# GpSimd waits until every issued gather is described at each third gather only

## The chip, the cores and the metric

The kernel runs on all 8 cores of one Trainium2 chip. Each core works on two images of its own and two neighbouring ones that the recurrent layer needs; the cores don't talk to each other. The metric is device microseconds of the slowest core, as a median of several executions. TensorE, VectorE, ScalarE, GpSimd and SyncE run side by side and are ordered by semaphores alone.

## What is computed

The reference puts four layers on a batch of 16 images with 64 channels and 56 x 56 pixels, each behind a group normalization and each added to its input:

```python
x = x + _L0_conv_ref(_gn(x), ...)   # attention of every pixel on every pixel
x = x + _L1_conv_ref(_gn(x), ...)   # deformable convolution, 3 x 3 taps
x = x + _L2_conv_ref(_gn(x), ...)   # diagonal LSTM, both directions
x = x + _L3_conv_ref(_gn(x), ...)   # adaptive deformable convolution, 3 x 3 taps
return x
```

The second and the fourth matter here. For each pixel and each of nine taps they compute a position between pixels, fetch the four pixels around it (64 channels each), weigh them, and apply a 64 x 64 matrix per tap:

```python
sampled = (hh * hw)[:, None] * gather(y0, x0) + (hh * lw)[:, None] * gather(y0, x0 + 1) + (lh * hw)[:, None] * gather(y0 + 1, x0) + (lh * lw)[:, None] * gather(y0 + 1, x0 + 1)
sampled = sampled * mask[:, None]
return jnp.einsum('nckhw,ock->nohw', sampled, wk)
```

## The kernel before

Two images lie on the 128 partitions at a time (a pair). The deformable layers are built by one function, `sampled_layer`, called twice: with the prefix `b_` for the first two layers together (two pairs per core) and with `d_` for the last (one pair). A pair is worked in 7 chunks (NCH) of 448 pixels of both images, a chunk in 7 tiles (TPC) of 128 pixels.

The pixels stand in a table in device memory, whose row holds a pixel and its neighbours. For a tile and a tap k, GpSimd issues one gather (L444): an indirect DMA that fetches for each of 128 partitions one stretch of 256 floats, by an index in `IU`. Nine gathers fill one of four buffers of `GB` (`b_gathered`, `d_gathered` in the profile). GpSimd writes the descriptors of a gather itself; when that is done, the gather is "described", and `described` counts one up (the argument `engine_sem`). When the data has landed, `gathered[g]` counts up by 16.

GpSimd's stream in these layers is gathers and waits, in the order of the code:

```python
wait_apart(pool, samples_ready, c * TPC + t + 1 - BACK[t] + TPC)
for k in range(TAPS):

    wait_apart(pool, described, (c * TPC + t) * TAPS + k + TAPS)
    n = (j * TPC + TILES[t]) * TAPS + k
    ix = IU[:, n:n + 1]
    pool.indirect_dma_start(GB[:, g, k, :], None, tables[m],
                            bass.IndirectOffsetOnAxis(ap=ix, axis=0),
                            engine_sem=described).then_inc(gathered[g], 16)
```

`wait_apart` is a wait on a semaphore followed by an instruction that does nothing, so that the wait isn't joined to the instruction behind it. Per tile GpSimd first waits until the buffer was emptied (`samples_ready`, 3, 4 or 7 tiles back, by `BACK`), per chunk until the indices are there (`coords_ready`), per pair until the table is written (`table_written`). Ahead of each gather it waits until all issued ones are described.

Behind a tile's gathers VectorE weighs the corners (`weigh_corners`, L949, which waits on `gathered`), adds columns (`add_columns`, L956) and rows (`add_rows`, L966). TensorE turns the samples (`turn_samples`, L601), ScalarE copies them out of PSUM (`evict_samples`, L753), and twice per chunk TensorE applies the taps (`apply_taps`, L611).

There are three stages with gathers. In the first, pair 0 is sampled while TensorE, ScalarE and VectorE also do the attention of pair 1: its steps are dealt out over the first 42 of 49 tiles (L554 scores, L739 and L744 relu and square, L1048 squares on VectorE, L573 sums of values). In its last 7 tiles the table of pair 1 is built. In the second stage pair 1 is sampled alone. After the LSTM, the third stage samples the last layer.

Of the kernel before, what the change touches and what calls it, by code (L numbers as in the profile page):

```python
# [32 lines left out]
TAPS = 9  # L33
TPC = 2 * CH // P
# [26 lines left out]
def wait_apart(eng, sem, value):  # L61

    eng.wait_ge(sem, value)
    eng.nop(nofuse=True)  # L64
# [77 lines left out]
def sampled_layer(nc, sem, PS, K, tag, x, xin, hs, out, tables, groups, taps, adaptive, pairs, att=None, out_stats=None):  # L142
# [5 lines left out]
    with ExitStack() as ctx:  # L148
# [3 lines left out]
        def sm(name):  # L152
            return sem(tag + name)
# [33 lines left out]
        described = sm("described")  # L187
# [77 lines left out]
        def rounds(eng, prepare, body):  # L265


            if att:
                body(0, None, None, None)
                body(1, 0, 1, (0, 0))  # L270
                body(None, 1, NCH + 1, None)
            else:
                prepare(0, 0)
                body(None, 0, 1, None)
# [126 lines left out]
        @block.gpsimd  # L401
        def _(pool):
            pool.memset(OW[:, :, :], 0.0).then_inc(zeroed, 1)
            pool.memset(OB[:, :], 0.0).then_inc(zeroed, 1)
            if att:
                pool.memset(WV[:, :], 0.0).then_inc(zeroed, 1)
            pool.memset(OM[:, :], 0.0).then_inc(zeroed, 1)
            pool.memset(GP[:, :], 0.0).then_inc(zeroed, 1)

            pool.sem_inc(g_ready, 1)  # L410
            pool.sem_inc(y_ready, 1)
            pool.sem_inc(y_stored, 1)
            pool.sem_inc(samples_ready, TPC)
            pool.sem_inc(samplesT_mm, 2)
            pool.sem_inc(samplesT_ready, 1)
            pool.sem_inc(conv_done, 1)
            pool.sem_inc(coords_ready, 1)
            pool.sem_inc(omT_mm, 1)
            pool.sem_inc(weighed, 1)
            pool.sem_inc(described, TAPS)  # L420
            if att:
                pool.sem_inc(relu_done, 1)
                pool.sem_inc(sum_done, A_BUFS)
                pool.sem_inc(xin_ready, 1)

            def body(i, m, q, nxt):
                if m is None:
                    return

                wait_apart(pool, table_written, m + 1)  # L430
                for j in range(NCH):
                    c = m * NCH + j

                    wait_apart(pool, coords_ready, q + j + 1)
                    for t in range(TPC):
                        g = t % G_BUFS

                        wait_apart(pool, samples_ready, c * TPC + t + 1 - BACK[t] + TPC)
                        for k in range(TAPS):

                            wait_apart(pool, described, (c * TPC + t) * TAPS + k + TAPS)
                            n = (j * TPC + TILES[t]) * TAPS + k
                            ix = IU[:, n:n + 1]
                            pool.indirect_dma_start(GB[:, g, k, :], None, tables[m],  # L444
                                                    bass.IndirectOffsetOnAxis(ap=ix, axis=0),
                                                    engine_sem=described).then_inc(gathered[g], 16)

            rounds(pool, lambda m, q: None, body)

        @block.tensor  # L450
# [1144 lines left out]
```

## Time and profile before

| | |
|---|---|
| median of 3 executions | 3311.28 us (3269.96 to 3319.5) |
| the profiled execution | 3269.96 us, span 3268.2 us on the slowest core |
| TensorE busy | 53% of the span |
| VectorE busy | 45% |
| GpSimd busy | 42% |
| ScalarE busy | 27% |
| gathers | 882 (`b_`) and 441 (`d_`), 868.1 and 424.9 us busy |
| granted TensorE clock | 0.736 of full speed on the slowest core |

The profile is of one execution on the slowest of the eight cores; the other cores' spans are 3254.0 to 3264.9 us. Times count from the start of the span. Idle time is put down to what ended it, as semaphores tell; "issue" is idle time for which the profile shows no such event. Idle time of an engine matters only where other engines wait for that engine.

### The profile page before, as it was taken

How to read it: one execution, taken by the hardware profiler on the slowest of the kernel's cores; microseconds unless marked ns; L12 is line 12 of the kernel's file. 1: busy time of each engine (PE TensorE's matmuls, PEld its weight loads, DVE VectorE, ACT ScalarE, POOL GpSimd, SP SyncE). 2: the span in 40 equal slices, each digit the busy share in tenths (PEclk: the TensorE clock that was granted, in tenths of full speed). 3: DMA queues.
4: the chain of work that ended last, by engine and by line, in shares of the span. 5: the costliest groups of instructions: out<-in, count | busy, mean ns of one | idle time of the engine just before them, and what ended most of it. 6: DMA issues, size and time to landing. Idle time of an engine off the chain costs nothing. (4 is left out here: it accounts for less than half of the span.)

```text
span 3268.2 us, 29260 instructions; the slowest of 8 cores (3254.0 to 3268.2 us)
## 1 busy us (share of the span) xinstructions
PE 1728.8 (53%) x9719; PEld 835.7 (26%) x9719; DVE 1465.3 (45%) x2298; ACT 886.3 (27%) x1787; POOL 1386.5 (42%) x1445
## 2 busy tenths in 40 slices
PE   5999968767776623332333222889853233323312
PEld 2222233222222211111111101788741111111100
DVE  4666645444444433333333334776562434243422
ACT  2444436444544310000000001776431000000000
POOL 0000035555555555555555552331013555555554
PEclk8999979888898766555565555999986556655655
DMA  3000052222222242222222225111223222222222
GB/s 75 1 1 1 13 156 73 79 83 82 76 80 80 74 141 79 81 77 80 81 80 76 81 81 119 36 28 33 39 39 87 77 77 80 79 77 76 79 78 64
DMA packets 160465, 228.78 MB, mean 70 GB/s; under 512 B 87070, under 2 KB 116190, under 8 KB 159678
## 3 DMA queue, kind: packets, MB, share of 16 engines
q0 software_dynamic: 63504, 173.49, 17.7%
q1 hardware_dynamic: 96814, 53.42, 6.8%
q8 instruction: 81, 1.33, 0.2%
q14 instruction: 66, 0.54, 0.1%
HBM read 195.77 MB, written 24.62 MB: 67 GB/s over the span
## 5 line engine op out<-in xcount | busy, mean ns | idle before, releaser
L444 POOL DMA_INDIRECT b_gathered<-table,b_iu x882 | 868.1, 984 | 1109.2 <-issue 580.8
L949 DVE TENSOR_TENSOR b_gathered<-b_gathered,PS 128x2304 f32<-128x2304 f32 x98 | 250.3, 2554 | 846.8 <-DMA b_gathered<-table,b_iu 846.7
L444 POOL DMA_INDIRECT d_gathered<-table,d_iu x441 | 424.9, 964 | 377.2 <-DMA d_gathered<-table,d_iu 316.3
L601 PE MATMUL PS<-ident,b_sample 128*128 128x128 f32 (+1 forms) x490 | 115.3, 392 | 698.9 <-DVE b_sample L966 554.7
L739 ACT ACTIVATE b_weights<-PS 128x896 f32<-128x896 f32 (+1 forms) x350 | 315.7, 911 | 281.9 <-PE PS L554 257.7
L573 PE MATMUL PS<-b_weights,b_values 128*64 128x448 f32 (+1 forms) x1400 | 354.4, 585 | 44.0 <-DVE b_weights L1048 27.8
L601 PE MATMUL PS<-ident,d_sample 128*128 128x128 f32 (+1 forms) x245 | 64.7, 430 | 544.7 <-DVE d_sample L966 374.2
L949 DVE TENSOR_TENSOR d_gathered<-d_gathered,PS 128x2304 f32<-128x2304 f32 x49 | 125.2, 2554 | 476.3 <-DMA d_gathered<-table,d_iu 476.3
L753 ACT ACTIVATE b_sampleT<-PS 128x512 f32<-128x512 f32 x98 | 58.5, 597 | 979.1 <-PE PS L601 931.5
L554 PE MATMUL PS<-b_key,b_key_parts 128*128 128x448 f16 (+1 forms) x700 | 260.2, 372 | 31.6 <-issue 13.1
L601 PEld LDWEIGHTS PS<-ident,b_sample 128*128 128x128 f32 (+1 forms) x490 | 76.1, 189 | 763.6 <-DVE b_sample L966 565.6
L554 PE MATMUL PS<-b_values,b_key_parts 128*128 128x448 f16 (+1 forms) x700 | 257.7, 368 | 0.0
L1275 PE MATMUL PS<-l_h_parts,l_gate_weights 128*128 128x221 f16 (+62 forms) x2640 | 218.6, 239 | 63.1 <-DVE l_h_parts L1424 56.8
L1053 DVE TENSOR_TENSOR b_weights<-b_weights 128x896 f32<-128x896 f32 (+1 forms) x175 | 189.5, 1091 | 113.4 <-ACT b_weights L739 113.2
L753 ACT ACTIVATE d_sampleT<-PS 128x512 f32<-128x512 f32 x49 | 29.3, 597 | 703.1 <-PE PS L601 703.1
L1275 PEld LDWEIGHTS PS<-l_h_parts,l_gate_weights 128*128 128x128 f16 x2640 | 188.1, 99 | 87.4 <-DVE l_h_parts L1424 73.8
L601 PEld LDWEIGHTS PS<-ident,d_sample 128*128 128x128 f32 (+1 forms) x245 | 42.9, 209 | 574.0 <-DVE d_sample L966 333.5
L611 PE MATMUL PS<-b_sampleT,b_wk 128*64 128x448 f32 x280 | 171.2, 769 | 25.1 <-ACT b_sampleT L754 22.4
L1324 ACT ACTIVATE l_gates<-PS 128x222 f32<-128x222 f32 (+63 forms) x444 | 125.6, 309 | 104.4 <-PE PS L1275 88.8
L554 PEld LDWEIGHTS PS<-b_key,b_key_parts 128*128 128x128 f16 (+1 forms) x700 | 70.2, 100 | 275.1 <-issue 243.6
L1179 POOL TENSOR_TENSOR l_normed_parts<-l_normed,l_normed_parts 128x208 f16<-128x208 f32 (+51 forms) x104 | 69.3, 812 | 160.7 <-ACT l_normed_parts L1173 160.7
L956 DVE TENSOR_TENSOR b_gathered<-b_gathered 128x1152 f32<-128x1152 f32 x98 | 132.9, 1356 | 2.9
(226 smaller groups left out, 2419.2 us busy)
## 6 DMA issues: line engine op xcount, KB each, us to landing
b_gathered<-table,b_iu POOLq DMA_INDIRECT x882
d_gathered<-table,d_iu POOLq DMA_INDIRECT x441
l_x<-x SPq DMA_DIRECT2D x16, 392.0 KB, 13.1
hs<-l_hT SPq DMA_DIRECT2D x111, 56.0 KB, 1.6
h_images<-hs SPq DMA_DIRECT2D x24, 224.0 KB, 4.7
table<-b_gathered SPq DMA_DIRECT2D x26, 128.0 KB
table<-d_gathered SPq DMA_DIRECT2D x26, 128.0 KB, 2.0
b_x_att<-in_x_dram SPq DMA_DIRECT2D x2, 1568.0 KB, 7.0
```

The costliest lines, as they stand in the source:

```text
L444: pool.indirect_dma_start(GB[:, g, k, :], None, tables[m], bass.IndirectOffsetOnAxis(ap=ix, axis=0), engine_sem=described).then_inc(gather ...
L554: mm = pe.matmul(PS[0:keys(k), 2 * (k % S_BUFS) + a, 0:CH], STACKED[:, a, k * P:k * P + keys(k)], TWICE[n][:, a, j * CH:(j + 1) * CH], sta ...
L573: mm = pe.matmul(PS[a * C:(a + 1) * C, 4, 0:CH], VT[0:n, k, a * C:(a + 1) * C], AW[0:n, k % A_BUFS, a, :], start=(k == 0), stop=(k == QT - 1),
L601: mm = pe.transpose(PS[0:n, 5, s * P:(s + 1) * P] if s < 4 else LAST_TURNED, S[:, t % 2, s * P:s * P + n], K.ident[:, :])
L611: mm = pe.matmul(PS[a * C:(a + 1) * C, 7, 0:CH], WK[rows, s, :], ST[rows, s, a * CH:(a + 1) * CH], start=(s == 0), stop=(s == 4), skip_gro ...
L739: act.activation(AW[0:n, k % A_BUFS], PS[0:n, 2 * (k % S_BUFS):2 * (k % S_BUFS) + 2, 0:CH], ACT.Relu).then_inc(relu_done, 1)
L753: act.activation(ST[:, 0:4, TILES[t] * P:(TILES[t] + 1) * P], PS[:, 5, :].rearrange("p (s f) -> p s f", s=4), ACT.Copy)
L949: v.tensor_tensor(g4, g4, w4, ALU.mult).then_inc(weighed, 1)
L956: v.tensor_tensor(gx[:, :, 0:P], gx[:, :, 0:P], gx[:, :, P:2 * P], ALU.add).then_inc(weighed, 1)
L1053: v.tensor_tensor(w, w, w, ALU.mult).then_inc(squared, 1)
L1275: mm = pe.matmul(gate_psum(t, q, lo, hi - lo), A[:, 1 + n, ORDER[q], w, :], HP[:, (t - 1) % 2, part, lo + n:hi + n], start=False, stop=(pa ...
L1324: act.activation(GS[:, q, lo:hi], gate_psum(t, q, lo, hi - lo), ACT.Tanh if q == 0 else ACT.Sigmoid)\
```

## The change

The wait on `described` stands ahead of taps 0, 3 and 6 only. Its value is the same as before at those taps, so it still waits until every gather issued so far is described. Ahead of the other six taps of a tile there is no wait and no empty instruction. Nothing else changes, and the instructions of the other engines stay as they were.

```diff
                         wait_apart(pool, samples_ready, c * TPC + t + 1 - BACK[t] + TPC)
                         for k in range(TAPS):
-
-                            wait_apart(pool, described, (c * TPC + t) * TAPS + k + TAPS)
+                            if k % 3 == 0:
+
+                                wait_apart(pool, described, (c * TPC + t) * TAPS + k + TAPS)
                             n = (j * TPC + TILES[t]) * TAPS + k
                             ix = IU[:, n:n + 1]
```

## Rows read from the trace of the kernel before

**Rows 1.** The page's first part: busy time, share of the span, instructions.
```profile
PE 1728.8 (53%) x9719; PEld 835.7 (26%) x9719; DVE 1465.3 (45%) x2298; ACT 886.3 (27%) x1787; POOL 1386.5 (42%) x1445
```

**Rows 2.** Busy time of each engine in the three stages with gathers.
```profile
core 4: us, PE busy (x) PEld busy (x) DVE busy (x) ACT busy (x) POOL busy (x), PEclk, DMA share, GB/s
...
438.80:1219.90 781.10, 536.82 (x2227) 199.79 (x2225) 347.31 (x378) 339.32 (x479) 440.36 (x442) 0.83 0.31 91
1219.90:1990.60 770.70, 230.46 (x541) 91.95 (x541) 257.41 (x273) 46.71 (x134) 427.73 (x441) 0.58 0.26 80
...
2485.40:3251.50 766.10, 217.79 (x526) 88.34 (x526) 280.48 (x408) 46.67 (x138) 424.93 (x441) 0.59 0.25 78
```

**Rows 3.** Waits: who waited for whom; us in total, times, longest us.
```profile
DVE b_gathered L949 <- DMA b_gathered<-table,b_iu: 846.7, 90, 12.7
...
POOL b_gathered L444 <- DMA b_gathered<-table,b_iu: 528.4, 705, 0.8
DVE d_gathered L949 <- DMA d_gathered<-table,d_iu: 476.3, 49, 16.9
...
POOL d_gathered L444 <- DMA d_gathered<-table,d_iu: 316.3, 422, 0.8
```

**Rows 4.** GpSimd in order of time: start, us; in brackets idle before, releaser.
```profile
447.07 0.94 POOL L444 DMA_INDIRECT b_gathered<-table,b_iu  x1 [0.75 <-DMA b_gathered<-table,b_iu]
448.76 0.94 POOL L444 DMA_INDIRECT b_gathered<-table,b_iu  x1 [0.75 <-issue]
...
494.97 1.41 POOL L444 DMA_INDIRECT b_gathered<-table,b_iu  x1 [0.75 <-issue]
```

**Rows 5.** GpSimd in order of time: memsets with no wait between them.
```profile
2008.94 2.65 POOL L1215 MEMSET l_gate_weights<- 128x3072 f16 x1
2011.53 0.21 POOL L1216 MEMSET l_bias_parts<- 128x128 bf16 x1
```

**Rows 6.** All engines in order of time, a gather that waited for VectorE.
```profile
1523.33 0.80 DVE L966 TENSOR_TENSOR b_sample<-b_gathered 128x576 f32<-128x576 f32 x1
1523.34 0.94 POOL L444 DMA_INDIRECT b_gathered<-table,b_iu  x1 [0.75 <-DMA b_gathered<-table,b_iu]
...
1525.34 0.94 POOL L444 DMA_INDIRECT b_gathered<-table,b_iu  x1 [1.05 <-issue]
```

**Rows 7.** The tile `b_gathered`: count, least/median/most ns, first and last start.
```profile
L444 POOL DMA_INDIRECT b_gathered<-table,b_iu x882: 944/944/2557, 438.8 to 1988.4; - x177
L949 DVE TENSOR_TENSOR b_gathered<-b_gathered,PS x98: 2534/2554/2556, 475.8 to 1991.1; 128x2304 f32<-128x2304 f32 x98
L956 DVE TENSOR_TENSOR b_gathered<-b_gathered x98: 1347/1357/1360, 478.4 to 1993.7; 128x1152 f32<-128x1152 f32 x98
L966 DVE TENSOR_TENSOR b_sample<-b_gathered x98: 739/759/834, 479.8 to 1995.1; 128x576 f32<-128x576 f32 x98
```

**Rows 8.** TensorE by line, 438.7 to 1118.5: busy, mean ns, idle before, releasers.
```profile
L573 PE MATMUL PS<-b_weights,b_values 128*64 128x448 f32 (+1 forms) x700 | 180.7, 595 | 29.7 <-DVE b_weights L1048 27.8 <-ACT b_weights L744 1.9
...
L601 PE MATMUL PS<-ident,b_sample 128*128 128x128 f32 (+1 forms) x205 | 41.0, 346 | 117.6 <-DVE b_sample L966 87.5 <-issue 30.0
```

**Rows 9.** Order of time: attention's last sums, pair 1's last table stores, its first gather.
```profile
1114.02 4.95 PE L573 MATMUL PS<-b_weights,b_values 128*64 128x448 f32 x12 [6.95 <-DVE b_weights L1048]
...
1165.74 1.06 SPq L344 DMA_DIRECT2D table<-b_weights  x2
...
1219.88 0.94 POOL L444 DMA_INDIRECT b_gathered<-table,b_iu  x1 [0.75 <-DMA b_gathered<-table,b_iu]
```

**Rows 10.** Order of time: the kernel's first gather, and one beside VectorE's work.
```profile
438.79 2.56 POOL L444 DMA_INDIRECT b_gathered<-table,b_iu  x1 [426.74 <-issue]
...
997.84 1.36 DVE L956 TENSOR_TENSOR b_gathered<-b_gathered 128x1152 f32<-128x1152 f32 x1
997.92 2.09 POOL L444 DMA_INDIRECT b_gathered<-table,b_iu  x1 [0.75 <-DMA b_gathered<-table,b_iu]
999.23 0.76 DVE L966 TENSOR_TENSOR b_sample<-b_gathered 128x576 f32<-128x576 f32 x1
```

## The prediction

> **What bounds the kernel now.** I read the page's busy shares first: no engine is busy for more than 53% of the span, and GpSimd stands at 42% [rows 1], so the busy shares alone name no limit. The busy time by stage, cut where the first and last gathers start, says more [rows 2]. Three stages hold gathers, 441 each (the row of the first counts one of the second's too): A, pair 0 sampled beside the attention of pair 1 (438.8 to 1219.9, 781.1 us); B, pair 1 sampled alone (770.7 us); C, the last layer (766.1 us). Together they are 2317.9 us of a span of 3268.2, 71%. Their lengths agree within 2% although TensorE is busy for 537, 230 and 218 us in them, VectorE for 347, 257 and 280. Three stages with different work and one length have one limit, and what they share is the gathers.
>
> The waits confirm it [rows 3]: VectorE's first product of a tile (L949) waits 846.7 us for gathers in A and B and 476.3 in C, and GpSimd itself sits idle before 705 + 422 of its gathers for at most 0.8 us each. The rows in order of time show the beat [rows 4]: a gather is shown busy for 0.94 or 0.95 us, then GpSimd is idle for 0.75, then the next starts; from start to start 1.69 us. Nine of these are 15.25 us, and 49 tiles are 747 us. Each stage is that number plus 19 to 34 us (gathers stretched, as the last of these rows is, and a few longer gaps).
>
> **The change, part by part.** Of nine waits on `described` per tile six go, each with its empty instruction. 6 x 147 tiles = 882 of 1323; 441 stay. Nothing is moved or added; the indices, buffers, transfers and the wait on `samples_ready` stay.
>
> *What one removed wait is worth.* No gather of this trace follows another without a wait, so the gap left, x, is bounded. Upper end: 0.75 us, as now. Lower end: the nearest rows of GpSimd are memsets that follow one another with no wait; the second starts 0.06 us before the first ends (2008.94 + 2.65 = 2011.59, against 2011.53) [rows 5]. Where between? The gap has the size of a semaphore's way to a gather: when GpSimd waited for VectorE instead (L966 ended at 1524.13, the gather started at 1525.34) it took 1.21 us through two waits with their empty instructions [rows 6], and through one wait 0.75 is in keeping. That way disappears for the second and third gather of a run, so I take x = 0, the row's value within 0.06, and keep 0.75 as the other end. A run of three then lasts 1.69 + 2 x 0.944 = 3.58 us in place of 5.08, a tile 10.75 in place of 15.25: 4.5 us saved per tile.
>
> *What becomes late next, in B and C.* VectorE needs 257.4 / 49 = 5.3 us a tile in B and 280.5 / 49 = 5.7 in C [rows 2], TensorE 4.7 and 4.4; both are far under 10.75. The next reuse of a buffer is three tiles back at the soonest, 32 us in the new pace, and the three products of a tile take 2.55 + 1.36 + 0.76 = 4.7 us once its data is there [rows 7]. So `samples_ready` stays early. The 16 DMA engines are busy for 0.25 to 0.26 of B and C; in the new pace that is 0.26 x 15.25 / 10.75 = 0.37. GpSimd stays the limit, and B and C give 98 x 4.5 = 441 us.
>
> *In A another engine takes over.* Attention ends near 1118.5, with TensorE's last sums [rows 9]. Of the 679.7 us from 438.8 to there TensorE waits 117.6 before its transposes of samples (L601) and 27.8 before L573 for squares that VectorE makes behind its tile's products [rows 8]. Both are waits that gathers cause. Without them TensorE's own work needs 534 us, without the first alone 562. The gathers of that stretch would need 679.7 x 10.75 / 15.94 = 458 (15.94 is 781.1 / 49). So TensorE sets the pace there, between 534 and 562. The rest of A, 101.4 us with 6.4 tiles, follows the gathers: minus 6.4 x 4.5 = 29, 72 us. A lasts 606 to 634; I take the middle, 620: 161 us saved. The rest holds a cover that must not run out: the last rows of pair 1's table leave at 1165.74 to 1166.80 and the first gather that reads it starts at 1219.88 [rows 9], 53 us of cover; 29 of it go, 24 are left.
>
> *Sum.* 441 + 161 = 602 us from the profiled execution's 3269.96 (its span and 1.8 around it): 2668. The median of the three runs shown, 3311.28, is 1.3% above that execution, and 2668 x 1.013 = 2702. I forecast 2700 us.
>
> *A page that speaks against this.* The 0.94 us busy and 0.75 us idle of a gather are the profile's own split of a start-to-start time of 1.69 [rows 4]. The Trainium skill, "Perfetto Trace Analysis", section "GPSIMD Engine Instruction", says that such spans are unreliable there and that instructions should be timed by start-to-start spacing. By that, the 1.69 could all be GpSimd's work and nothing would be saved: the first rival.
>
> **The rivals.**
> *No change.* The 0.75 us belongs to a gather itself (fetching indices, closing it, starting the next), not to the wait. For it: the gap is the same 0.75 or 0.76 whatever the profile names as its end. Against it: the memsets [rows 5], and the gap of 1.05 after a later release [rows 6], which shows that a release, not only GpSimd's own work, times a gather's start. Time: 3270, or 3311 by the median.
>
> *A part of it.* x between 0.35 and 0.65, as part of the gap is the gather's own. At x = 0.5 a tile is 10.75 + 6 x 0.5 = 13.75 us, 1.5 saved; 147 x 1.5 = 220 us: 3050, or 3090 by the median. A then follows its gathers again (13.75 against 13.2 for TensorE, 562 / 42.6 tiles).
>
> *Slower: a gather that starts on the heels of another is described more slowly.* Waiting until the one before is described may be what keeps a gather at 0.94 us. Place: the second and third of each run. For it: gathers do stretch when something is in their way, to 1.41 [rows 4], to 2.09 later in stage A, and to 2.56 for the first of the kernel [rows 10]. Against it: the stretched ones stand beside VectorE's work (the one of 2.09 beside L956 and L966), not beside another gather, and 944 ns is both the least and the median of 882 [rows 7]. It decides from a start-to-start time above 1.69 us inside a run. At 2.09 + 0.06 = 2.15 us a tile is 5.08 + 12.9 = 18.0, 2.7 more: 147 x 2.7 = 397 us, 3667, or 3710 by the median.
>
> **How the numbers follow.** The forecast, with x from -0.06 to 0.35: 0.5. Its own range: at -0.06, B and C lose 35 us more and A at best 14 (its lower end), 2668 - 49 = 2619; at 0.35 B and C pay 98 x 6 x 0.35 = 206 and A some 14 (its upper end), 2888, or 2925 by the median. So 2620 to 2925. A part of it: 0.14. No change: 0.16. Slower: 0.2, since no row shows a gather right behind another and nothing but the memsets speaks for how it goes. The range over the first three cases is 2620 to 3350 (the median of before plus 1.2%), which leaves out the slower case alone, 0.2. A difference within 2% is about what a measurement of this kernel can't tell from no change: faster by over 2% is the forecast and the part, 0.64; within 2% 0.16; slower by over 2% 0.2.
>
> **What the changed kernel's profile would show.** If right: within a run of three starts stand 0.9 to 1.0 us apart and every third 1.69; a tile takes 10.8 to 11.3 us in B and C, whose lengths fall to about 550 and 546; L949's wait for gathers falls by about 4.5 us a tile; in A TensorE's wait before L601 nearly goes, and A lasts over 600. If it is no change, starts stay 1.69 us apart with longer busy spans. If slower, the second and third gather of a run show the stretch, and the first doesn't. Wrong in a single step: a table of pair 1 that comes late would show as a long idle time before the first gather of B; VectorE held up by runs of gathers as spans of L956 above 1.36 us.

## The result, and the profile after

The changed kernel takes 0.9435 of the time of the kernel before, with a 95% interval of 0.9356 to 0.9513: faster by 5.6%. That ratio, like all ratios below, takes of each kernel only the executions within 1.5% of its fastest, here 3 of 12 (3076.5 to 3120.82 us). The medians over all executions are 3205.49 us (12, from 3076.5 to 3283.13) against 3281.58 (13, from 3268.84 to 3333.27), 2.3% apart. The profiled execution took 3248.46 us. The forecast was 2700.

The spans of its cores come first; four cores have gained 9 to 11% and the other four 0.4 to 5.7%:

```profile
core 0: 2925.2 us, clock 0.751
core 1: 2908.0 us, clock 0.749
core 2: 2958.1 us, clock 0.752
core 3: 2924.1 us, clock 0.757
core 4: 3080.6 us, clock 0.756
core 5: 3182.5 us, clock 0.745
core 6: 3085.9 us, clock 0.751
core 7: 3246.4 us, clock 0.748
```

Before, all eight were within 3254.0 to 3268.2 us. In all 12 runs cores 0 to 3 took 2889 to 2972 us, and a core of the other die was the slowest. The medians of the two dies are 2.3 to 8.1% apart in these 12, and at most 1.0% in the 22 executions of the kernel before whose cores are listed beside the experiments, so the change brings the difference about. The granted clock does not explain it in the profiled execution: core 7 has 0.748 and core 0 0.751. So there are two results to read: what the change did on a quiet die (core 0), and what took it back on the other (core 7).

**The quiet die.** The busy times of the three stages on core 0, in the order A, B, C, with the columns of [rows 2]:

```profile
core 0: us, PE busy (x) PEld busy (x) DVE busy (x) ACT busy (x) POOL busy (x), PEclk, DMA share, GB/s
429.50:1099.60 670.10, 519.23 (x2245) 193.02 (x2242) 349.54 (x378) 338.70 (x479) 469.77 (x441) 0.88 0.36 106
1099.60:1747.40 647.80, 222.05 (x541) 89.88 (x541) 258.49 (x273) 46.76 (x134) 448.75 (x441) 0.61 0.31 94
2258.20:2907.00 648.80, 218.75 (x526) 87.82 (x526) 279.90 (x408) 46.66 (x138) 449.83 (x441) 0.61 0.30 91
```

Against [rows 2], which are core 4's, A is 111.0 us shorter, B 122.9 and C 117.3 (core 0 itself took 781.9, 766.2 and 764.8 us before). VectorE's and TensorE's busy times in B and C have hardly moved. GpSimd in order of time on core 0 answers to [rows 4]:

```profile
1400.25 0.94 POOL L445 DMA_INDIRECT b_gathered<-table,b_iu  x1 [0.75 <-DMA b_gathered<-table,b_iu]
1401.50 0.95 POOL L445 DMA_INDIRECT b_gathered<-table,b_iu  x1 [0.30 <-issue]
1402.75 0.95 POOL L445 DMA_INDIRECT b_gathered<-table,b_iu  x1 [0.30 <-issue]
1404.45 0.95 POOL L445 DMA_INDIRECT b_gathered<-table,b_iu  x1 [0.75 <-DMA b_gathered<-table,b_iu]
```

A gather that waits still has 0.75 us of idle time ahead of it; one that doesn't has 0.30 on cores 0, 2, 4 and 6 and 0.27 on cores 1, 3, 5 and 7. It isn't zero. From start to start inside a run that is 1.25 and 1.215 us.

**The other die.** The waits of core 7 (us in total, times, longest us), in which "remote" means that the trace shows nothing on this core that set the awaited count just before:

```profile
ACT b_sampleT L754 <- remote: 479.5, 33, 41.6
...
POOL b_gathered L445 <- DVE b_sample L967: 345.6, 33, 24.8
...
ACT d_sampleT L754 <- remote: 242.6, 13, 46.3
...
DVE b_sample L967 <- remote: 193.8, 10, 40.2
```

Core 0 has no row with "remote"; there the same ScalarE line waits for TensorE alone:

```profile
ACT b_sampleT L754 <- PE PS L602: 755.2, 97, 14.0
```

All remote waits of ScalarE and VectorE together are 1448 us on core 7, 1477 on core 5, 0 on cores 0 to 3 and at most 25 on any core of the kernel before. They stand almost only at instructions that wait for a count of TensorE: L754 and L967 (`samplesT_mm`), L740 (`scores_ready`), L685 and L693 (the offsets), L977 (`conv_done`), L993 (`sum_done`). The order of time in stage A of core 7 shows whether TensorE itself is late:

```profile
745.67 1.43 PE L612 MATMUL PS<-b_sampleT,b_wk 128*64 128x448 f32 x3
...
747.04 0.36 PE L555 MATMUL PS<-b_key,b_key_parts 128*128 128x448 f16 x1
...
747.90 0.97 PE L574 MATMUL PS<-b_weights,b_values 128*64 128x448 f32 x4
...
748.80 0.36 PE L555 MATMUL PS<-b_key,b_key_parts 128*128 128x448 f16 x1
...
749.66 0.97 PE L574 MATMUL PS<-b_weights,b_values 128*64 128x448 f32 x4
```

```profile
756.85 0.94 POOL L445 DMA_INDIRECT b_gathered<-table,b_iu  x1 [0.27 <-issue]
758.07 0.95 POOL L445 DMA_INDIRECT b_gathered<-table,b_iu  x1 [0.27 <-issue]
765.78 0.94 POOL L445 DMA_INDIRECT b_gathered<-table,b_iu  x1 [6.77 <-DVE b_sample L967]
```

```profile
763.03 0.62 DVE L977 TENSOR_TENSOR b_x_res<-b_x_res,PS 128x448 f32<-128x448 f32 x1 [34.91 <-remote]
763.69 0.63 DVE L980 BATCH_NORM_STATS2 x_stats<-b_x_res 128x6 f32<-128x448 f32 x1
...
764.53 0.92 ACT L740 ACTIVATE b_weights<-PS 128x896 f32<-128x896 f32 x1 [22.12 <-remote]
```

TensorE finished the last taps of an image (L612, whose end sets `conv_done`) by 747.1 and went on with scores and values until 750.6. VectorE, which waits for `conv_done`, starts at 763.03, some 16 us after the count was due; ScalarE, which waits for scores (L555) that were made at 747.04 or at the latest at 748.80, starts at 764.53. TensorE worked on while its counts didn't arrive. Both counts came after GpSimd's last gather had ended (759.02): it had run out of buffers, because VectorE, stuck behind L977, had not released one.

A remote wait is idle time and longer than the lateness in it. The longest lateness at L754 on this core is in B, where VectorE and ScalarE wait for the same transposes:

```profile
1720.72 0.77 PE L602 MATMUL PS<-ident,b_sample 128*128 128x128 f32 x5
...
1756.76 0.60 ACT L754 ACTIVATE b_sampleT<-PS 128x512 f32<-128x512 f32 x1 [41.58 <-remote]
1756.83 0.76 DVE L967 TENSOR_TENSOR b_sample<-b_gathered 128x576 f32<-128x576 f32 x1 [25.60 <-remote]
```

The transposes ended at 1721.49, and both engines start some 35 us later, after 21 more gathers. On core 7 L754 starts over 1.5 us late at 51 of 147 tiles, on core 0 at none; 37 of the 51 counts came while gathers went on without a longer gap than usual, so they need no pause to arrive. Counts of the other engines are not late: on core 7 TensorE starts L602 at most 0.8 us after VectorE and ScalarE have done what it waits for, and VectorE starts its squares (L1049) 0.03 us after ScalarE, as on core 0.

So this is the loop that takes the gain back: late counts of TensorE, late products and evictions, no free buffer, and GpSimd idle for 345.6 us before gathers of A and B. Core 7 takes 211 us more than core 1 in A, 92 in B and 41 in C.

### The profile page after: what moved, and what is told of

Same layout as the page of the kernel before. It is cut to its first block and busy times, and to the rows that moved or that the text cites. A ratio compares the mean times of both kernels' runs of the same rounds, so it can differ in the third digit from the quotient of the medians.

```text
span 3246.4 us, 28378 instructions; the slowest of 8 cores (2908.0 to 3246.4 us)
## 1 busy us (share of the span) xinstructions
PE 1686.3 (52%) x9719; PEld 813.8 (25%) x9719; DVE 1463.6 (45%) x2298; ACT 888.5 (27%) x1787; POOL 1440.5 (44%) x1445
## 3 DMA queue, kind: packets, MB, share of 16 engines
q0 software_dynamic: 63504, 173.49, 17.8%
## 5 line engine op out<-in xcount | busy, mean ns | idle before, releaser
L445 POOL DMA_INDIRECT b_gathered<-table,b_iu x882 | 898.7, 1019 | 1127.0 <-issue 631.4
L445 POOL DMA_INDIRECT d_gathered<-table,d_iu x441 | 448.3, 1017 | 272.8 <-issue 108.4
L740 ACT ACTIVATE b_weights<-PS 128x896 f32<-128x896 f32 (+1 forms) x350 | 315.8, 912 | 397.9 <-PE PS L555 276.7
L602 PE MATMUL PS<-ident,b_sample 128*128 128x128 f32 (+1 forms) x490 | 98.6, 348 | 445.0 <-DVE b_sample L967 281.8
L555 PE MATMUL PS<-b_key,b_key_parts 128*128 128x448 f16 (+1 forms) x700 | 259.7, 371 | 126.3 <-ACT b_weights L740 87.9
L754 ACT ACTIVATE b_sampleT<-PS 128x512 f32<-128x512 f32 x98 | 58.5, 597 | 853.5 <-remote 479.5
L602 PE MATMUL PS<-ident,d_sample 128*128 128x128 f32 (+1 forms) x245 | 54.9, 377 | 441.9 <-issue 222.4
L555 PE MATMUL PS<-b_values,b_key_parts 128*128 128x448 f16 (+1 forms) x700 | 258.4, 369 | 0.0
L612 PE MATMUL PS<-b_sampleT,b_wk 128*64 128x448 f32 x280 | 171.0, 769 | 150.5 <-ACT b_sampleT L755 108.8
L602 PEld LDWEIGHTS PS<-ident,b_sample 128*128 128x128 f32 (+1 forms) x490 | 65.5, 168 | 508.5 <-issue 293.6
L754 ACT ACTIVATE d_sampleT<-PS 128x512 f32<-128x512 f32 x49 | 29.3, 597 | 582.5 <-remote 242.6
L967 DVE TENSOR_TENSOR b_sample<-b_gathered 128x576 f32<-128x576 f32 x98 | 74.1, 757 | 222.8 <-remote 193.8
L555 PEld LDWEIGHTS PS<-b_key,b_key_parts 128*128 128x128 f16 (+1 forms) x700 | 69.8, 100 | 374.1 <-issue 343.0
L602 PEld LDWEIGHTS PS<-ident,d_sample 128*128 128x128 f32 (+1 forms) x245 | 36.5, 183 | 467.5 <-issue 296.7
L459 PE MATMUL PS<-b_gp,b_ow 128*64 128x448 f32 x252 | 124.8, 652 | 44.8 <-ACT b_sampleT L755 41.7
```

The lines of the kernel that those rows point to most:

```text
L445: pool.indirect_dma_start(GB[:, g, k, :], None, tables[m], bass.IndirectOffsetOnAxis(ap=ix, axis=0), engine_sem=described).then_inc(gather ...
L459: mm = pe.matmul(PS[0:C, bank, 0:CH], OW[:, k, :], win, start=(k == 0), stop=(k == TAPS - 1), skip_group_check=True)
L555: mm = pe.matmul(PS[0:keys(k), 2 * (k % S_BUFS) + a, 0:CH], STACKED[:, a, k * P:k * P + keys(k)], TWICE[n][:, a, j * CH:(j + 1) * CH], sta ...
L602: mm = pe.transpose(PS[0:n, 5, s * P:(s + 1) * P] if s < 4 else LAST_TURNED, S[:, t % 2, s * P:s * P + n], K.ident[:, :])
L612: mm = pe.matmul(PS[a * C:(a + 1) * C, 7, 0:CH], WK[rows, s, :], ST[rows, s, a * CH:(a + 1) * CH], start=(s == 0), stop=(s == 4), skip_gro ...
L740: act.activation(AW[0:n, k % A_BUFS], PS[0:n, 2 * (k % S_BUFS):2 * (k % S_BUFS) + 2, 0:CH], ACT.Relu).then_inc(relu_done, 1)
```

## The experiments

Which die is disturbed goes with the chip: cores 0 to 3 for `met`, `nops`, `tile` and `landed` on one chip and for `paced`, `tile_landed`, `split` and `after_again` on a second, and cores 4 to 7 for the others, on two more. The diffs show the loop's lines alone. "Remote" is the total of ScalarE's and VectorE's remote waits on the worst core of the profiled execution.

**What is the price of a wait?** In `met` a wait that is always met stands in place of each removed one, in `nops` six empty instructions.

```diff
                             if k % 3 == 0:
                                 wait_apart(pool, described, ...)
+                            else:
+                                wait_apart(pool, zeroed, ZEROED)
```

```diff
                             if k % 3 == 0:
                                 wait_apart(pool, described, ...)
+                            else:
+                                for _ in range(6):
+                                    pool.nop(nofuse=True)
```

> In place of each removed wait stands a wait for a count that has long been reached, with its empty instruction. It tells apart what the removed 0.48 us per gather was (0.75 before, 0.27 now). If it was the way of the count from one gather to the next, the gap inside a run stays near 0.27 us plus two instructions, at most 0.45, and cores 0 to 3 take 2925 to 3080 us. If it was the price of the two instructions, the gap is 0.75 again and all cores take about 3265. On cores 4 to 7: if late counts of TensorE come from gathers that follow each other without a wait for their description, they are late here too (over 300 us of waits with a releaser named remote on a core); if they come from the rate, they follow the gap.

> In place of each removed wait stand six empty instructions, so that gathers of a run follow each other without a wait but later. An empty instruction costs what this run shows; at 0.08 us the gap is 0.75 us, the rate that of the kernel before, and every core takes about 3265 us if nothing but the pace counts. If the missing wait itself delays TensorE's counts on cores 4 to 7, those show hundreds of us of waits with the releaser remote at this pace too, and take 3300 to 3500 us while cores 0 to 3 take 3265; if the pace does it, cores 4 to 7 show under 50 us, as before, and all cores agree within 1%.

GpSimd in order of time in `met` (core 4) and in `nops` (core 4):

```profile
1402.12 0.94 POOL L446 DMA_INDIRECT b_gathered<-table,b_iu  x1 [0.75 <-DMA b_gathered<-table,b_iu]
1403.36 0.95 POOL L446 DMA_INDIRECT b_gathered<-table,b_iu  x1 [0.30 <-issue]
1404.62 0.94 POOL L446 DMA_INDIRECT b_gathered<-table,b_iu  x1 [0.30 <-issue]
```

```profile
1406.22 0.94 POOL L447 DMA_INDIRECT b_gathered<-table,b_iu  x1 [0.75 <-DMA b_gathered<-table,b_iu]
1407.47 0.95 POOL L447 DMA_INDIRECT b_gathered<-table,b_iu  x1 [0.30 <-issue]
1408.72 0.94 POOL L447 DMA_INDIRECT b_gathered<-table,b_iu  x1 [0.30 <-issue]
```

The gap inside a run stays at 0.30 us, as on core 4 of the changed kernel. Neither a met wait nor six empty instructions cost anything that shows, so the 0.45 to 0.48 us that the change saves per gather are the price of waiting for a count that isn't there yet: its way from gather to gather, and whatever can start only when it has come. 0.27 to 0.30 us is left without any wait. The empty instructions were meant to slow the pace and did not; `nops` says nothing on pace. Both kernels behave like the changed one: quiet die 2890 to 2923 us, slowest core 3114 and 3123 in the profiled executions, remote 1105 and 971 us.

**A faster pace.** In `tile` the condition is `k == 0`: one wait in nine.

> The wait for described gathers stands at the first gather of a tile only, so runs of nine. Undisturbed (cores 0 to 3) a tile is 1.69 + 8 x 1.215 = 11.41 us in place of 12.37, 0.96 less over 147 tiles: 141 us off 2924, some 2785 to 2830. If longer runs hold TensorE's counts back longer, cores 4 to 7 show single waits well above 46 us and take more than now, 3250 to 3500; if it is the rate, they rise less and take 3050 to 3250; if cores 4 to 7 are slowed by something else that has nothing to do with the gathers, they gain the same 100 to 140 us as cores 0 to 3.

Quiet die 2715 to 2827 us, slowest core 3284, remote 1495 us; the median is 3353.68 us (4 runs, 3261.55 to 3539.62) against 3275.99 before. Single remote waits are no longer than in the changed kernel (44.3 us at most, against 46.3). The kernel with the fastest quiet die has a slower median than the one before.

**A pause per tile.** `landed` adds a wait to the changed kernel, `tile_landed` adds it to `tile`, and `split` to `tile` with each wait kept in stage A.

```diff
+                            if k == 0 and t > 0:
+                                wait_apart(pool, gathered[(t - 1) % G_BUFS],
+                                           (c * USES[(t - 1) % G_BUFS] + (t - 1) // G_BUFS + 1) * 16 * TAPS)
                             if k % 3 == 0:                       # tile_landed: k == 0
                                 wait_apart(pool, described, ...)  # split: k == 0 or (att and m == 0)
```

> As the changed kernel (a wait at each third gather), and at a tile's first gather GpSimd also waits until all of the tile before has landed in the samples buffer, so once per tile nothing is under way. A landing takes 2.0 to 2.8 us from the issue, so a tile grows by 1 to 2 us, and cores 0 to 3 take 2924 + 147 to 294 = 3070 to 3220 us. If TensorE's counts get through as soon as gathers pause, no wait with the releaser remote is longer than a tile (about 14 us) on cores 4 to 7, and these take the same as cores 0 to 3, within 2%. If a pause of that size does nothing, they stay 5 to 10% above.

> Runs of nine gathers without a wait, as in the run tile, but at a tile's first gather GpSimd also waits until the tile before has landed. The wait for landed gathers cost about 1.3 us a tile in the run landed (14.5 us against 13.2), so a tile is 11.65 + 1.3 = 13 us, as long as one of the changed kernel without disturbance (13.2). If a moment with nothing under way lets TensorE's counts through, all eight cores agree within 2% at 2880 to 2960 us, with no remote wait above 15 us. If the pace decides, the disturbed die behaves as in the changed kernel: 3030 to 3280 us.

> Beside attention (pair 0 of the first layer) GpSimd waits at each gather, as before, and also for a tile's landing; elsewhere as in the run tile_landed. Stage A then takes as long as before or up to 60 us more (780 to 840 us), B and C about 650 us each. If the pause is enough everywhere this is slower than tile_landed by 100 to 150 us, on every core alike: 3010 to 3100. If the stage beside attention can't stand the pace of tile_landed on the disturbed die, this is the faster of the two.

`landed` is even: 3108.8 to 3167.9 us over all cores, remote 67, ratio 0.9686 [0.9655, 0.9718]. `tile_landed` has the same pause in each tile and is not: quiet die 2971 to 3042, slowest core 3202, remote 931. So a moment with nothing under way is not enough. `split` took 3191 to 3211 (ratio 0.9713 [0.9606, 0.9821], so not surely over 2% faster): its stage A grew to 872 us, more than forecast for it, since the pause came on top of every wait; its remote waits are 233 us on one core.

**The pace without a wait.** `paced` and `paced336` keep the one wait per tile and put work in GpSimd's way: 448 or 336 numbers cleared in a tile that nobody reads.

```diff
                             if k == 0:
                                 wait_apart(pool, described, ...)
+                            else:
+                                pool.memset(PAD[32 * (k % 4):32 * (k % 4) + 32, k // 4 % 2, :], 0.0)
```

> The wait for described gathers stands at the first gather of a tile only, as in the run tile, and ahead of each other gather GpSimd clears 448 numbers of a tile of its own that nobody reads (a memset, by the rows of longer ones some 0.4 us). So no gather of a run waits for another, and they start about as far apart as before, some 1.6 to 1.75 us. If late counts of TensorE come from gathers without a wait in between, the four cores of the disturbed die show over 500 us of waits with the releaser remote, as in the run tile (822 to 1495), and are over 5% longer than the other four, which take 3150 to 3350 us. If it is the pace, the two dies agree within 2% and remote waits stay below 100 us on a core.

> As the run paced, with 336 numbers to clear in place of 448. That took 0.47 us and set 1.633 us from start to start; this one should take some 0.37, so 1.53 us, a tile 1.69 + 8 x 1.53 = 13.9 us in place of 14.76 and the time 3168 - 147 x 0.85 = 3045 us, if the disturbed die still stands this pace (1.55 us on average; 1.64 gave at most 119 us of remote waits on a core, 1.49 with a pause per tile up to 935). If it doesn't, remote waits of over 300 us show on one or two of its cores, and the slowest takes 3080 to 3200.

GpSimd in order of time in `paced`, core 3:

```profile
1501.04 0.95 POOL L447 DMA_INDIRECT b_gathered<-table,b_iu  x1 [0.16 <-issue]
1502.04 0.46 POOL L444 MEMSET b_pad<- 32x448 f32 x1
1502.67 0.95 POOL L447 DMA_INDIRECT b_gathered<-table,b_iu  x1 [0.16 <-issue]
```

Eight of nine gathers wait for no other, and start 1.63 us apart. All cores agree within 3151 to 3167 us, remote 119 us at most, a little over the 100 expected: the missing waits as such do little harm. At the pace of `paced336` one core (stage A: 804 us against 725 on the quiet die) shows 310 us, and the kernel's median is 3140.9 (ratio 0.9456 [0.9414, 0.9497]), 96 us above the 3045 expected if the die stood this pace: the other of the two cases expected came true.

**What in the pace?** `half` is `tile` with half of each row fetched, `rows64` is `tile` with half of the rows. Both leave half of the samples at zero, so their output is not the reference's.

```diff
-                            pool.indirect_dma_start(GB[:, g, k, :], None, tables[m],
+                            pool.indirect_dma_start(GB[:, g, k, 0:2 * C], None, tables[m][:, 0:2 * C],  # half
-                            ix = IU[:, n:n + 1]
+                            ix = IU[0:P // 2, n:n + 1]                                                  # rows64
+                            pool.indirect_dma_start(GB[0:P // 2, g, k, :], None, tables[m],             # rows64
```

> As the run tile (runs of nine gathers, some 1.2 us from start to start inside a run), but each row that is fetched has half its numbers: 128 in place of 256. The other half of the samples buffers holds zeros, so samples are wrong; GpSimd clears the buffers once per layer (some 16 us in all). GpSimd describes as many rows per time as in tile, and the DMA engines move half of the bytes, some 55 GB/s in B and C in place of 107 (80 before). If TensorE's counts are held up by the bytes, the remote waits of the disturbed die fall below 100 us and all cores take 2720 to 2840 us. If they are held up by the pace at which rows are described, whatever their size, they stay at 800 to 1500 us on a core, and the slowest core takes over 3200 us.

> As the run tile (a wait at a tile's first gather only), but each gather fetches 64 rows in place of 128, into half of the partitions; the other half of the buffers holds zeros, so samples are wrong. GpSimd clears the buffers once per layer (some 16 us in all). A gather of 64 rows should be busy for 0.5 to 0.94 us, so inside a run 0.77 to 1.21 us from start to start: more gathers per time than in tile, or as many (1.295 on average there), but 53 to 83 rows per us where tile has 99, the changed kernel 87, paced 78 and before 74. If rows per time hold TensorE's counts up, remote waits stay below 150 us on every core and all cores agree within 2% or so. If gather instructions per time do, the disturbed die shows 800 us or more on at least two cores.

The DMA queue of the gathers (packets, MB, share of 16 engines' span), in `tile` and in `rows64`, both on core 7, and then GpSimd in order of time in `rows64`, core 7:

```profile
q0 software_dynamic: 63504, 173.49, 21.2%
```

```profile
q0 software_dynamic: 42336, 86.79, 9.8%
```

```profile
1507.47 0.90 POOL L446 DMA_INDIRECT b_gathered<-table,b_iu  x1 [0.27 <-issue]
1508.64 0.91 POOL L446 DMA_INDIRECT b_gathered<-table,b_iu  x1 [0.27 <-issue]
```

Half the bytes move, and the disturbance stays: `half` has a remote total of 1252 us and a slowest core of 3164, `rows64` 1300 and 3184. In `rows64` a gather of 64 rows takes 0.90 us where one of 128 takes 0.945, so in B it describes 49 x 9 x 64 rows in 580.8 us, 49 per us, fewer than the kernel before (49 x 9 x 128 in 770.7, 73). What is left of the pace is the gather instruction with its counts, whatever it fetches. All kernels in the order of that pace in stage B (its length over 441 gathers, on the cores of the quiet die), each from one profiled execution, on several chips:

| kernel | us per gather in B | quiet die, us | slowest core, us | remote, us |
|---|---|---|---|---|
| before | 1.74 to 1.75 | 3254 to 3261 | 3268 | 25 |
| paced | 1.65 | 3151 to 3161 | 3167 | 119 |
| landed | 1.62 to 1.65 | 3109 to 3164 | 3168 | 67 |
| paced336 | 1.60 | 3075 to 3089 | 3167 | 310 |
| split (A: 1.97) | 1.50 to 1.56 | 3143 to 3201 | 3201 | 233 |
| tile_landed | 1.50 to 1.56 | 2971 to 3042 | 3202 | 931 |
| changed kernel | 1.45 to 1.47 | 2908 to 2958 | 3246 | 1477 |
| half | 1.37 to 1.39 | 2802 to 2829 | 3164 | 1252 |
| rows64 | 1.31 to 1.37 | 2726 to 2787 | 3184 | 1300 |
| tile | 1.30 to 1.39 | 2715 to 2827 | 3284 | 1495 |

The disturbance sets in between 1.65 and 1.5 us per gather, whether waits, pauses or clearing hold the pace. How strong it is varies from execution to execution: two more profiles of the changed kernel (`after_again`, `after_third`, below) have 768 and 1153 us of remote waits and slowest cores of 3027 and 3128 us.

**A kernel that uses this.** Where TensorE's counts are late, stage A loses most, since attention hangs on them too. `mixed` goes at the pace of `paced` in A and like the changed kernel in B and C; `two_paces` clears 448 numbers in A and 336 in B and C. `mixed_again`, `after_again` and `after_third` repeat kernels beside others on one chip.

```diff
+                            paced = att and m == 0
-                            if k % 3 == 0:
+                            if k == 0 or not paced and k % 3 == 0:
                                 wait_apart(pool, described, ...)
+                            elif paced:
+                                pool.memset(PAD[32 * (k % 4):32 * (k % 4) + 32, k // 4 % 2, :], 0.0)
```

> The changed kernel as it is, on the same chip as the three others. Cores of one die 2890 to 2970 us, at least two of the other die above 3050, the slowest 3070 to 3290. If the disturbed die belongs to the chip, it is the same die in all four runs.

> Stage A (beside attention) goes at the pace of the run paced (747 to 751 us, without disturbance), B and C as the changed kernel (a wait at each third gather). On the undisturbed die 3168 - (727 + 726) + (640 + 642) = 2997 us. On the disturbed die the changed kernel lost most in A (771 to 871 us against 667 to 670) and 1 to 90 us in B and C, so the slowest core should take 3000 to 3110 us, below the median of the changed kernel (3134 to 3205). If the disturbance comes as strongly in B and C once A is calm, it takes over 3150.

> Paced everywhere: 448 numbers cleared ahead of a gather in stage A (1.633 us from start to start), 336 in B and C (1.53). The run paced336 had no wait of GpSimd for VectorE in B and C of its disturbed core, the run paced none in A. So all cores should agree within 1.5% at 747 + 704 + 702 in the three stages, 3168 - (727 - 704) - (726 - 702) = 3120 us, less if B and C stretch less. The changed kernel on the same chip: 2900 to 2970 on one die and 3030 to 3330 at its slowest core.

> The run mixed once more, on the same chip as the changed kernel: undisturbed cores 2980 to 3015 us, slowest core 3010 to 3170. If it beats the changed kernel, its median is at least 2% below that one's.

> The changed kernel on the same chip as the three others: undisturbed cores 2890 to 2970 us, slowest core 3030 to 3330, median 3130 to 3210.

`after_again` took 3133.62 us (3028.85 to 3334.85, so its slowest cores spread wider than expected), with cores 0 to 3 the disturbed ones. `mixed` took 3072.6 us (4 runs, 3011.7 to 3166.77), ratio 0.9196 [0.9163, 0.923]. Then on one chip, over all executions of each: `mixed_again` 3032.52 us (3001.07 to 3116.63), ratio 0.9157 [0.9087, 0.9227]; `two_paces` 3138.91 (3108.2 to 3204.64, with no remote wait in the profiled execution, but two of four executions above 3150, which I had not expected); `after_third` 3170.31 (3128.7 to 3240.61); before 3293.55. The kernel to keep is `mixed`: its quiet die is slower than the changed kernel's (2988 to 3003 us against 2889 to 2924 in the profiled executions), but its slowest core is faster by 4.3% in the median. Core 5 of `mixed_again` had 715 us of remote waits in the profiled execution, 446 in B, 269 in C and none in A, and lost 28 and 22 us in the two (669 and 665 us against 641 and 643 on core 1); core 5 of `mixed` lost 77 and 18 against its core 1. In `after_third` core 5, with 766 us, lost 127 in A (789 against 662 on core 1). There cores 0 and 1 of the other die had remote waits too, 84 and 56 us.

## Why the prediction was wrong in its size

**Right: the gathers bound A, B and C.** On the quiet die all three stages shrank with the gathers while the work of the other engines stayed. **Right: the 0.75 us contain a count's way.** The rival "no change" falls: with a wait that is already met the gap is 0.30 us (`met`). The Trainium skill, "Perfetto Trace Analysis", section "GPSIMD Engine Instruction", asks for start-to-start spacing; by it a gather costs 1.215 to 1.25 us, neither the 0.94 of the shown span nor the 1.69 of the beat with its wait, and the rows of the changed kernel agree. **Right: no gather is slower on the heels of another.** Its span stays at 0.94 to 0.95 us. Longer ones (over 1 us) are 53 in B on core 0 where core 4 had 24, and each of them stands beside VectorE's work, as in [rows 10]. The rival "slower" had the wrong mechanism, though the median of `tile` is above that of the kernel before, for another reason.

**Wrong: "so I take x = 0".** x is 0.27 to 0.30 us. The memsets [rows 5] were the wrong neighbour: two of them follow one another with no gap, and a gather needs its own 0.27 even when nothing holds it. In B and C this is 49 x 6 x 0.30 = 88 us each on core 0. The forecast's own case reached to 0.35, so x lies inside it, near its end; at 0.3 that sum gives 2668 + 176 + 12 = 2856 us, and the quiet die took 2908 to 2958. That the 3050 to 3090 us of the rival "a part of it" are near what the ratio 0.9435 gives (3096) is chance, since that rival explains no difference between cores.

**Mis-sized: the surcharge of a stage for stretched gathers,** kept as it was. GpSimd's busy time for 441 gathers rose from 427.73 to 448.75 us in B and from 424.93 to 449.83 in C, 21 and 25 us. Forecast for B and C were 441 us; measured are 122.9 + 117.3 = 240. The gap takes 176 of the difference and the stretch 46, together 222, which is more than the 201 missing; the rest is some 20 us of longer gaps of GpSimd that were in B and C before and have gone.

**Wrong: "In A another engine takes over".** That followed from x = 0. A lasts 670 us on core 0, 1.52 us per gather, and GpSimd hardly waits for anyone there, so the gathers stay the limit. TensorE by line on core 0 up to attention's last sums (429.4 to 1018.3) answers to [rows 8]:

```profile
L602 PE MATMUL PS<-ident,b_sample 128*128 128x128 f32 (+1 forms) x206 | 34.4, 302 | 53.6 <-DVE b_sample L967 32.7 <-issue 20.9
```

It still waits 53.6 us before its transposes (117.6 before), and this stretch lasts 589 us, over the 534 to 562 of the forecast. Whether TensorE would set the pace with faster gathers this kernel doesn't show. The table of pair 1 came in time on core 0, as forecast; on core 5 the first gather of B waited 9.08 us for it.

**Wrong, and the step that sets the time: "So `samples_ready` stays early".** That sum took the three products of a tile as 4.7 us after its data, and on the quiet die it holds: core 0 waits 0.9 us for VectorE before all gathers of A and B. On the other die it doesn't: the last product also waits for a count of TensorE, whose way the sum put at nothing, and on core 7 such counts came up to 35 us late (L602 to L754), so that GpSimd waited 345.6 us for buffers in A and B. VectorE's own spans are as before (L957 1347 to 1359 ns on core 7), so the sign that I named for trouble, longer spans of the products, could not show it; the wait ahead of them did. On core 0, without it, the changed kernel takes 2925.2 us in place of 3260.8, a ratio of 0.897; on the slowest core 3246.4 in place of 3268.2.

What stays open: by which way the gathers hold TensorE's counts up, why on one die only, and whether it is the instruction of GpSimd or the counts that each gather sets (each has both in every kernel here). That counts of TensorE alone are hit was read from the traces, not tried.

A rival stands untested: the recording of the profile itself. Every execution listed here has recorded spans and clocks, so none shows the kernel without recording, and the traces lose count records on the disturbed die. Of 1338 counts that GpSimd's instructions set and 26576 of transfers, core 0 of the changed kernel has 1338 and 26510 on record, core 7 841 and 9078. Core 7 of the kernel before, where no count is late, already has only 1167 and 24819, and in `two_paces` cores 4 to 7 lose records without one remote wait, so lost records alone do not make counts late. Whether recording has a part in it, no run shows.

The Trainium skill, "DMA: Bandwidth & Descriptors", section "Why a DMA increments its semaphore by 16 and not by 1", says that a transfer described by GpSimd ends in 16 counts, whatever its shape. The traces agree in this much: the queue's packets fall from 48 to 32 per gather (63504 and 42336 over 1323) when the bytes are halved, and of either 16 are packets of 4 bytes. They don't depend on the bytes of the rows, and neither do the late counts. Whether those 16 are what TensorE's counts queue behind, no run here shows.

## What to carry to other kernels

Price a removed wait with the nearest instruction of the same kind, not with one that merely stands unwaited, and keep the gap between the bounds as a case of its own. When a wait that also sets the pace of an engine is taken away, look at every core: a loop of counts between engines (gather, product, transpose, eviction, free buffer) can lose on one die what the engine gained, and then the slowest core decides. Tell the idle time before an instruction from the lateness of what it waited for: the first holds honest waiting too. A pace that is set on purpose, only in the stage where the late counts hurt, kept most of the gain here.

## What the runs showed of the hardware that I had not expected

- A gather of 64 rows takes 0.90 us and one of 128 rows 0.945; with half of the bytes it stays at 0.94 to 0.95 (`half`).
- Six empty instructions, or a met wait, behind a gather add nothing to the gap of 0.30 us, which would fit their passing while the gather is busy; a memset of 32 x 448 numbers (0.46 us) shortens the next gather's gap to 0.16.
- The gap of a gather without a wait is 0.30 us on cores 0, 2, 4 and 6 and 0.27 on cores 1, 3, 5 and 7.
- In these recorded executions, counts that TensorE sets reach other engines late, by up to 35 us on core 7 at L754, mainly on one die of a chip, when gathers start every 1.5 us or faster on average; the matmuls behind them run on, and counts of VectorE and ScalarE are not late.
- Where a die is hit, it is the same one in all executions on a chip: cores 0 to 3 on two chips, cores 4 to 7 on two others.
